# A two-layer adaLN MoE block: how routed token rows reach their expert tiles

## The chip, the cores and the metric

The kernel runs on one core of a Trainium2 chip. The metric is the device time of one execution in microseconds. The kernel before was timed in 3 runs: median 404.04 us (400.24 to 404.82).

## The reference, cut to what matters

2048 tokens of width 256 (4 samples of 512) go through two layers. Layer 1, to which the change belongs, computes for each token a shared SwiGLU and the sum of its two best experts out of 8, weighted by a softmax over those two:

```
x = x + _L0_ffn_ref(_L0_cond_ref(x, ...), ...)
h = _L1_cond_ref(x, cond_8, W_base, b_base, As, Bs)          # per sample linear + LoRA mix
shared = sum_i swiglu(h, sh_gate[i], sh_up[i], sh_down[i])    # 2 shared experts, F = 352
w, sel = top_k(softmax(h @ gate_w), 2);  w = w / sum(w)
routed = sum_e Wte[:, e] * swiglu(h, exp_gate[e], exp_up[e], exp_down[e])   # 8 experts
x = x + shared + routed
```

## The kernel before, in words

Every float32 operand is split into two float16 parts, high and low, and each product is made of three matmuls (PASSES). Layer 0 and the projection of layer 1 take the first 150 us; w1 (all expert weights) is loaded in 16 pieces meanwhile and split by ScalarE and GpSimd.

The shared experts of layer 1 are done densely, in 4 chunks of 512 tokens with ST = 6 tiles of the hidden width each, so 24 shared tiles. A shared tile is `gate_up(i)` on TensorE (12 matmuls of 512 columns, 6 for the last tile of a chunk), silu on ScalarE, product on VectorE, high part on ScalarE, low part on VectorE (`shared_act`, `shared_dve`). `down(c)` (72 matmuls of 256 columns) closes a chunk and `accumulate(c)` adds it to x1. EARLY = 18 of the shared tiles (chunks 0 to 2) run before the routed tiles, the rest after them. The dictionary DOWN says behind which shared tile each `down` stands: chunk 0 behind tile 7, chunk 1 behind tile 17, chunk 2 behind tile 19.

The routed experts work on tiles of 128 rows that belong to one expert. There are TILES = 39 of them, enough for any split of the 4096 token-expert pairs. The router (`take_logits`, `largest`, `second` at shared tile 2), the ranks within each expert (matmuls in `ranks()` at tile 4), `groups()` (tile 4) and `slots()` (tile 5) give for every token and choice k its slot, 0 to 39 x 128 - 1. All of it is VectorE work in between the shared tiles, in an order written out by hand.

To bring rows into slot order the kernel uses a table in HBM, `slot_rows`, of 39 x 128 rows of 1028 bytes (512 float16 of the token, high and low, and a 4-byte destination row). SP first fills it with zeros and dummy destinations (14 DMAs, line 359). GpSimd then scatters into it: for k = 0 and 1 and each of 16 token tiles one indirect DMA (line 449), 32 in all, with the destinations rewritten between the two halves (line 445). When all have landed, SP loads tile after tile (`load`, line 363) and its 128 destinations (line 372). TensorE turns the rows (line 1198), multiplies by gate and up (line 986), VectorE and ScalarE make the activation (lines 956, 608, 613, 959), TensorE turns and multiplies by down, ScalarE writes `yb` (line 619), and GpSimd puts the 128 results to their destinations in the HBM table `results` by an indirect DMA (line 458). In GpSimd's queue a put waits until the put before it has landed (line 455). TensorE's steps are software pipelined: in step s it turns the rows of tile s+2, does down for tile s-1, turns the activations of tile s, and does gate and up for tile s+2. Two row buffers alternate; s_ra counts the tiles whose rows are turned.

At the end SP waits for all puts (line 383), loads `results` in 8 DMAs and the two choices are weighted and added.

On TensorE the wait for s_idx at line 1123, in front of `down(0)`, protects bank 6, from which VectorE reads the ranks: `down` uses banks 4 to 7.

Of the kernel before, what the change touches and what calls it, by code (L numbers as in the profile page):

```python
# [22 lines left out]
P = 128  # L23
# [17 lines left out]
def build_program(nc, cond_row, cond_er, xT, x, wc, mask, bias0, router, w0, wbase, bias1, lora_a, lora_b,  # L41
# [29 lines left out]
    DOWN = {ST + 1: 0, EARLY - 1: 1, EARLY + 1: 2}  # L71
# [3 lines left out]
    ROW = 2 * D + 2  # L75
    w1_flat = w1.rearrange("p e w -> p (e w)")
    slot_rows = nc.dram_tensor("slot_rows", (TILES * P, ROW), F16).ap()

    results = nc.dram_tensor("results", (P + K_TOP * N, D), F32).ap()

    with ExitStack() as ctx:
# [6 lines left out]
        def flat(ap):  # L88
# [18 lines left out]
        zrow = sb("zrow", [P, ROW], F16)  # L107
# [23 lines left out]
        xs = xrow[:, :, 0:2 * D].rearrange("p t (a k n) -> p t a k n", a=2, k=KT)  # L131
        place = xrow[:, :, 2 * D:ROW].bitcast(I32)
# [27 lines left out]
        ids = sb("ids", [P, 2], I32)  # L160
# [25 lines left out]
            "s_zero",  # L186
# [48 lines left out]
            "s_scat",  # L235
# [35 lines left out]
        s_ids = [sem(f"s_ids{c}") for c in range(2)]  # L271
# [56 lines left out]
        def _(sp):  # L328
# [21 lines left out]
            sp.dma_start(wb_in[:], wbase).then_inc(sm["s_lw"], 16)  # L350
            for i in range(NP):
# [3 lines left out]
                if i == 0:  # L355
                    sp.wait_ge(sm["s_const"], 1)
# [5 lines left out]
            def load(i, par):  # L362
                sp.dma_start(rows[:, par], slot_rows[bass.ds(i * P, P), :]).then_inc(s_row[par], 16)

            def step(s, par):
                if known(s + 4):
                    sp.wait_ge(sm["s_ra"], s + 3)
                    load(s + 4, par)
                if known(s):
                    if again(s):  # L370
                        sp.wait_ge(s_put[par], landed(s - 2, par))
                    sp.dma_start(ids[:, par:par + 1].bitcast(F16),
                                 slot_rows[bass.ds(s * P, P), 2 * D:ROW]).then_inc(s_ids[par], 16)
# [10 lines left out]
            for c in range(B):  # L384
                for k in range(K_TOP):
                    at = P + k * N + c * S
# [10 lines left out]
        def _(pool):  # L397
# [11 lines left out]
            nc.gpsimd.memset(zrow[:, 0:2 * D], 0.0)  # L409
            nc.gpsimd.iota(zrow[:, 2 * D:ROW].bitcast(I32), [[0, 1]], base=0, channel_multiplier=1)  # L410
            nc.gpsimd.iota(place, [[P, NT], [0, 1]], base=P, channel_multiplier=1)
# [28 lines left out]
            pool.wait_ge(sm["s_zero"], 16 * (NP - 2))  # L440
            pool.wait_ge(sm["s_idx"], 1)
            for k in range(K_TOP):
                if k:
                    pool.wait_ge(sm["s_scat"], 16 * NT)
                    link(nc.gpsimd.iota(place, [[P, NT], [0, 1]], base=P + N, channel_multiplier=1))
                for t in range(NT):
                    if not k:
                        pool.wait_ge(sm["s_rows"], t + 1)
# [3 lines left out]
            for i in range(TILES):  # L452
                q = i % 2
                if i >= 1:
                    pool.wait_ge(s_put[1 - q], landed(i - 1, 1 - q))
# [179 lines left out]
        def _(dve):  # L635
# [282 lines left out]
            for i in range(EARLY):  # L918
# [8 lines left out]
                if i == 5:  # L927
                    slots()
# [388 lines left out]
```

## Time and profile before

| | |
|---|---|
| median of 3 timed runs | 404.04 us (400.24 to 404.82) |
| profiled execution, first to last instruction | 423.3 us |
| mean granted TensorE clock, share of 2.4 GHz | 0.941 |
| TensorE matmul busy | 371.6 us (88%) |
| VectorE busy | 255.6 us (60%) |
| ScalarE busy | 181.4 us (43%) |
| GpSimd busy | 150.8 us (36%) |
| DMA moved | 46.54 MB (HBM read 29.70, written 16.55) |
| row loads from slot_rows | 39 of 128.5 KB, 2.1 us to landing |
| puts of results | 39, 2.4 us to landing |

The profile is of one execution, which is not one of the timed runs. Its own time, as a timed run would give it, is not recorded: only its span is known, which is 19.2 us above the median of the timed runs. A timed run counts from outside the first and last instruction, the span between them. Busy shares are averages over stages with different limits.

### The profile page before, as it was taken

The numbers are of one execution on the slowest core, as the hardware profiler recorded it, in microseconds if no ns is written. First come the engines' busy times: TensorE is split into PE (matmuls) and PEld (weight loads), VectorE is DVE, ScalarE is ACT, GpSimd is POOL, SyncE is SP. The second block draws the span as 40 slices with busy tenths as digits, with TensorE's granted clock in tenths as the row PEclk, the third lists the DMA queues.
The fourth block names the chain that finished last, engine by engine and source line by source line (L and its number), as shares of the span: only waits on it lengthen the run. The fifth ranks groups of instructions, "written<-read, shape, count | busy, mean of one in ns | idle before, by whom it ended". The sixth has DMA issues, their size and how long they took to land.

```text
span 423.3 us, 8003 instructions
## 1 busy us (share of the span) xinstructions
PE 371.6 (88%) x2614; PEld 224.7 (53%) x2615; DVE 255.6 (60%) x566; ACT 181.4 (43%) x314; POOL 150.8 (36%) x128
## 2 busy tenths in 40 slices
PE   7789399999999999892325999999999999999993
PEld 2334254455454454460102466777777777775661
DVE  3996979998666637640113535565565565555475
ACT  5258426758466664430113413333333333332460
POOL 2646405543525520076770000223322223322444
PEclk9969889999999999997556999999999999999997
DMA  7925413663664500022221002232223222221952
GB/s 239 379 64 218 159 40 107 206 192 105 206 192 129 185 0 2 0 102 100 87 100 37 2 12 53 64 99 75 75 75 89 84 76 75 75 59 42 312 185 99
DMA packets 31894, 46.54 MB, mean 110 GB/s; under 512 B 9249, under 2 KB 23585, under 8 KB 31745
## 3 DMA queue, kind: packets, MB, share of 16 engines
q1 hardware_dynamic: 28464, 36.94, 28.8%
q0 software_dynamic: 3408, 9.33, 6.3%
q8 instruction: 13, 0.21, 0.2%
q14 instruction: 9, 0.07, 0.1%
HBM read 29.70 MB, written 16.55 MB: 109 GB/s over the span
## 4 chain that ended last, share of the span: by engine, by line
PE 62%; DVE 15%; another core or an unknown queue 8%; ACT 5%; DMA 4%; issue 3%; POOL 0%; SPq 0%; POOLq 0%; ACTq 0%; DVEq 0%
PE bank L986 52%; PE bank L1214 3%; PE bank L1128 2%; PE bank L1198 2%; DVE wacc L674 2%; DMA w1s<-results 2%; DVE prod L897 2%; DVE wacc L654 2%; DMA x<-wc 1%; DMA results<-yb,ids 1%; DVE x L885 1%; PE bank L1042 1%; ACT sil L585 1%; ACT acts L595 1%
## 5 line engine op out<-in xcount | busy, mean ns | idle before, releaser
L986 PE MATMUL bank<-hs,w1s 128*128 128x512 f16 x264 | 64.6, 400 | 26.7 <-issue 17.4
L986 PE MATMUL bank<-w0s,hs 128*128 128x512 f16 x384 | 87.6, 383 | 0.1
L458 POOL DMA_INDIRECT results<-yb,ids x39 | 37.4, 959 | 130.5 <-ACT yb L619 117.4
L986 PE MATMUL bank<-w1s,rT 128*128 x468 | 76.2, 313 | 1.5 <-DVE rT L950 1.5
L437 POOL TENSOR_TENSOR w1s<-piece,w1s 128x1360 f16<-128x1360 f32 x16 | 44.6, 2797 | 66.8 <-ACT piece L546 66.8
L810 DVE SCALAR_TENSOR_TENSOR x<-bank,coef,x 128x256 f32<-128x256 f32 x128 | 54.8, 477 | 19.0 <-PE bank L986 18.6
L986 PEld LDWEIGHTS bank<-w0s,hs 128*128 128x128 f16 x384 | 37.5, 99 | 43.3 <-issue 1.6
L986 PEld LDWEIGHTS bank<-hs,w1s 128*128 128x128 f16 x264 | 25.9, 102 | 61.6 <-issue 25.6
L986 PEld LDWEIGHTS bank<-w1s,rT 128*128 128x128 f16 x468 | 44.0, 98 | 22.0 <-issue 2.0
L986 PE MATMUL bank<-w1s,aT 128*128 (+1 forms) x351 | 44.8, 272 | 0.8 <-DVE aT L943 0.8
L613 ACT ACTIVATE ract<-prod 128x352 f16<-128x352 f32 x39 | 19.4, 497 | 58.4 <-DVE prod L956 57.4
L449 POOL DMA_INDIRECT slot_rows<-xrow,idx x32 | 31.0, 968 | 31.2 <-issue 31.2
L950 DVE COPY rT<-bank 128x256 f32<-128x256 f32 x39 | 16.5, 424 | 31.6 <-PE bank L986 12.5
L1128 PE MATMUL bank<-w1s,acts 128*128 128x256 f16 (+1 forms) x288 | 35.2, 273 | 0.4 <-DVE idx L867 0.4
L986 PEld LDWEIGHTS bank<-w1s,aT 128*128 128x128 f16 (+1 forms) x351 | 32.7, 98 | 4.5 <-issue 0.9
L959 DVE TENSOR_TENSOR ract<-prod,ract 128x352 f16<-128x352 f32 x39 | 20.5, 525 | 21.9 <-ACT ract L613 21.4
L585 ACT ACTIVATE sil<-bank 128x512 f32<-128x512 f32 (+1 forms) x24 | 14.2, 591 | 41.9 <-remote 34.5
L897 DVE SCALAR_TENSOR_TENSOR prod<-bank,sil 128x512 f32<-128x512 f32 (+1 forms) x24 | 16.5, 686 | 25.3 <-ACT sil L585 15.6
L1128 PEld LDWEIGHTS bank<-w1s,acts 128*128 128x128 f16 (+1 forms) x288 | 25.6, 97 | 10.4 <-issue 6.8
L608 ACT ACTIVATE sil<-bank 128x352 f32<-128x352 f32 x39 | 18.1, 463 | 29.9 <-PE bank L986 29.9
L543 ACT ACTIVATE w1s<-piece 128x1360 f16<-128x1360 f32 x16 | 21.3, 1330 | 13.2 <-DMA piece<-w 13.2
L902 DVE TENSOR_TENSOR acts<-prod,acts 128x512 f16<-128x512 f32 (+1 forms) x24 | 16.7, 697 | 16.0 <-ACT acts L595 14.6
(141 smaller groups left out, 463.6 us busy)
## 6 DMA issues: line engine op xcount, KB each, us to landing
piece<-w SPq DMA_DIRECT2D x16, 680.0 KB, 4.6
rows<-slot_rows SPq DMA_DIRECT2D x39, 128.5 KB, 2.1
slot_rows<-zrow SPq DMA_DIRECT2D x11, 385.5 KB, 6.0
w1s<-results SPq DMA_DIRECT2D x6, 512.0 KB, 8.3
x<-wc SPq DMA_DIRECT2D x4, 512.0 KB, 6.5
w1s<-xT SPq DMA_DIRECT2D x4, 512.0 KB, 7.0
w1s<-w SPq DMA_DIRECT2D x4, 512.0 KB, 9.7
x<-x SPq DMA_DIRECT2D x1, 2048.0 KB, 9.3
```

The costliest lines, as they stand in the source:

```text
L437: nc.gpsimd.tensor_tensor(w1s[:, LO, i * PIECE:(i + 1) * PIECE], piece[:, i % 2], w1s[:, HI, i * PIECE:(i + 1) * PIECE], ALU.subtract).the ...
L449: pool.indirect_dma_start(slot_rows, bass.IndirectOffsetOnAxis(idx[:, k, t:t + 1], 0), xrow[:, t], None).then_inc(sm["s_scat"], 16)
L458: pool.indirect_dma_start(results, bass.IndirectOffsetOnAxis(ids[:, q:q + 1], 0), yb[:, q], None).then_inc(s_put[q], 16)
L543: nc.scalar.activation(w1s[:, HI, i * PIECE:(i + 1) * PIECE], piece[:, i % 2], ACT.Copy, scale=SW).then_inc(sm["s_pchi"], 1)
L585: nc.scalar.activation(sil[0:M, p], gate, ACT.Silu, scale=1.0 / (SH1 * SW)).then_inc(sm["s_sil"], 1)
L608: nc.scalar.activation(sil[:, q, 0:F], bank[2 * q][:, 0:F], ACT.Silu, scale=1.0 / (SH1 * SW)).then_inc(sm["s_rsil"], 1)
L613: nc.scalar.activation(ract[:, q, HI], prod[:, q, 0:F], ACT.Copy).then_inc(sm["s_rhi"], 1)
L810: nc.vector.scalar_tensor_tensor(x1[:, t], bank[(n + a) % 4][:, h * D:(h + 1) * D], coef[:, t, e:e + 1], x1[:, t], ALU.mult, ALU.add).then ...
L897: nc.vector.scalar_tensor_tensor(prod[0:M, p], up, SA / (SH1 * SW), sil[0:M, p], ALU.mult, ALU.mult).then_inc(sm["s_prod"], 1)
L959: nc.vector.tensor_tensor(ract[:, q, LO], prod[:, q, 0:F], ract[:, q, HI], ALU.subtract).then_inc(sm["s_rlo"], 1)
L986: mm = nc.tensor.matmul(out_ap, l, r, start=(i == 0), stop=(i == len(terms) - 1))
L1128: mm = nc.tensor.matmul(bank[4 + q][:, 0:D], acts[0:SR[f], c % 2, f, a, q * P:(q + 1) * P], w_dn(b, f), start=(f == 0 and n == 0), stop=(f ...
```

## The change: what it does

The table `slot_rows` and everything around it go: its zero fill, the scatter, the tile loads and the id loads. The token rows are stored once, in token order, in `token_store` (2048 rows of 1024 bytes), by four DMAs on SP (`keep`). The map from slot to token, which is the inverse of the map that `slots()` gives, is made on chip. For each of the 32 entries n (choice k, token tile t) VectorE writes a one-hot row of the slot's position in its tile (`hot_lanes`, 128 columns, into hot_lo) and of its tile number (`hot_tiles`, 39 columns, times n + 2, into hot_hi), and one pass over all 32 x 39 makes the same with the token's lane. TensorE multiplies them up in 32 matmuls of 78 columns (`inverse`, bank 6), and `slot_tokens` turns the result into row_in (token row of each slot) and row_out (destination, a dummy row where the slot is empty). GpSimd fetches the rows of tile i by an indirect DMA (`fetch`), four tiles ahead of its step, and puts the results as before, without the wait for the put before. `down(0)` moves from behind shared tile 7 to behind tile 8, and `tile_experts` from VectorE's tile 6 to tile 8.

The core of the diff:

```diff
-    DOWN = {ST + 1: 0, EARLY - 1: 1, EARLY + 1: 2}
+    DOWN = {ST + 2: 0, EARLY - 1: 1, EARLY + 1: 2}
...
@@ SP
-                if i >= 2:
-                    first, end = ((i + n - 2) * TILES // (NP - 2) for n in range(2))
-                    sp.dma_start(slot_rows[first * P:end * P, :].rearrange("(i p) w -> p i w", p=P),
-                                 zrow[:].unsqueeze(1).to_broadcast([P, end - first, ROW])).then_inc(sm["s_zero"], 16)
...
-            sp.wait_ge(sm["s_scat"], 16 * K_TOP * NT)
-            load(0, 0)
-            load(1, 1)
-            run_tiles(sp, step, 4)
+                if i in (8, 12):
+                    keep(i // 4 - 2)
+
+            keep(2)
+            keep(3)
@@ GpSimd
-            for k in range(K_TOP):
...
-                    pool.indirect_dma_start(slot_rows, bass.IndirectOffsetOnAxis(idx[:, k, t:t + 1], 0),
-                                            xrow[:, t], None).then_inc(sm["s_scat"], 16)
-            for i in range(TILES):
...
+            pool.wait_ge(sm["s_tok"], 16 * B)
+            pool.wait_ge(sm["s_rowid"], 1)
+
+            def fetch(i):
+                if i >= 2:
+                    pool.wait_ge(sm["s_ra"], i - 1)
+                pool.indirect_dma_start(rows[:, i % 2], None, token_store,
+                                        bass.IndirectOffsetOnAxis(row_in[:, i:i + 1], 0)).then_inc(s_row[i % 2], 16)
+
+            def put(i):
+                pool.wait_ge(sm["s_ry"], i + 1)
+                pool.indirect_dma_start(results, bass.IndirectOffsetOnAxis(row_out[:, i:i + 1], 0),
+                                        yb[:, i % 2], None).then_inc(s_put[i % 2], 16)
+
+            for s in range(-4, TILES + 1):
+                if known(s + 4):
+                    fetch(s + 4)
+                if known(s - 1):
+                    put(s - 1)
@@ VectorE
-                nc.vector.tensor_copy(idx[:], st[:, 7:9]).then_inc(sm["s_idx"], 1)
+                link(nc.vector.tensor_copy(idx[:], st[:, 7:9]))
+                link(nc.vector.tensor_scalar(idx[:], idx[:], 7, None, ALU.arith_shift_right))
+                link(nc.vector.tensor_copy(slot_hi[:], idx[:].rearrange("p k t -> p (k t)")))
+                link(nc.vector.scalar_tensor_tensor(slot_lo[:], slot_hi[:], -float(P),
+                                                    st[:, 7:9].rearrange("p k t -> p (k t)"), ALU.mult, ALU.add))
+
+            def hot_lanes(k):
+                dve.wait_ge(sm["s_pclo"], NP)
+                for n in range(k * NT, (k + 1) * NT):
+                    nc.vector.tensor_scalar(hot_lo[:, n], lane16[:], slot_lo[:, n:n + 1], None, ALU.is_equal)
+
+            def hot_tiles():
+                for n in range(ENTRIES):
+                    ins = nc.vector.tensor_scalar(hot_hi[:, n, 1], tile16[:], slot_hi[:, n:n + 1], float(n + 2),
+                                                  ALU.is_equal, ALU.mult)
+                link(ins)
+                nc.vector.tensor_scalar(hot_hi[:, :, 0], hot_hi[:, :, 1], 0.0, lane[:, 0:1], ALU.is_gt,
+                                        ALU.mult).then_inc(sm["s_hot"], 1)
+
+            def slot_tokens():
+                dve.wait_ge(sm["s_inv"], 1)
...               (one copy from bank 6 and six operations of 39 columns)
+                nc.vector.tensor_scalar(row_in[:], row_f[:], 0.0, None, ALU.max).then_inc(sm["s_rowid"], 1)
...
                 if i == 5:
                     slots()
+                    hot_lanes(0)
                 if i == 6:
+                    hot_lanes(1)
+                    hot_tiles()
+                if i == 7:
+                    slot_tokens()
+                if i == 8:
                     tile_experts()
@@ TensorE
-                                pe.wait_ge(sm["s_idx"], 1)
+                                pe.wait_ge(sm["s_rowid"], 1)
...
+            def inverse():
+                pe.wait_ge(sm["s_hot"], 1)
+                for n in range(ENTRIES):
+                    mm = nc.tensor.matmul(bank[6][:, 0:2 * TILES], hot_lo[:, n],
+                                          hot_hi[:, n].rearrange("p a i -> p (a i)"),
+                                          start=(n == 0), stop=(n == ENTRIES - 1))
+                mm.then_inc(sm["s_inv"], 1)
...
+                if i == 7:
+                    inverse()
                 if i in DOWN:
                     down(DOWN[i])
```

Each of these calls stands behind the shared tile i of its engine's own order: VectorE's at i == 6 come behind `shared_dve(6)`, TensorE's `inverse()` behind `gate_up(7)`.

## Rows read from the trace of the kernel before

**Rows 1.** The page: span, and TensorE's busy tenths in 40 slices of 10.6 us.

```profile
span 423.3 us, 8003 instructions
...
PE   7789399999999999892325999999999999999993
```

**Rows 2.** Windows: stretch, length, busy us (x instructions) of PE, PEld, DVE, ACT, POOL, clock, DMA share, GB/s.

```profile
191.20:226.50 35.30, 9.29 (x25) 2.77 (x25) 3.89 (x6) 3.06 (x6) 22.09 (x24) 0.61 0.28 97
226.50:251.10 24.60, 24.59 (x138) 13.27 (x138) 11.38 (x18) 9.19 (x15) 0.00 (x0) 0.93 0.00 1
251.10:381.00 129.90, 128.37 (x1187) 99.83 (x1186) 74.84 (x192) 47.27 (x115) 34.51 (x36) 1.00 0.27 74
```

**Rows 3.** The chain of waits, in order of time: start us, us, what.

```profile
186.66 18.55 another core or an unknown queue
...
206.62 7.18 another core or an unknown queue
...
215.19 9.92 another core or an unknown queue
```

**Rows 4.** Timeline, 186 to 206: start us, us, engine, line, operation, tiles, [idle before <-releaser].

```profile
187.31 3.84 PE L986 MATMUL bank<-hs,w1s 128*128 128x512 f16 x17
...
202.31 0.42 DVE L912 SCALAR_TENSOR_TENSOR x<-bank,x 128x256 f32<-128x256 f32 x1 [13.74 <-remote]
...
205.24 0.60 ACT L585 ACTIVATE sil<-bank 128x512 f32<-128x512 f32 x1 [18.58 <-remote]
```

**Rows 5.** The table slot_rows: instructions, ns min/median/max, first and last start us; landing of its DMAs.

```profile
L363 SPq DMA_DIRECT2D rows<-slot_rows x39: 16/333/433, 223.4 to 370.4; - x39
...
L449 POOL DMA_INDIRECT slot_rows<-xrow,idx x32: 956/960/1168, 179.4 to 220.8; - x32
...
DMA to landing us min/median/max: 2.0/2.2/6.9
```

**Rows 6.** Timeline, 175 to 181: end of the slots, TensorE and VectorE around it.

```profile
175.45 2.76 PE L986 MATMUL bank<-hs,w1s 128*128 128x512 f16 x12 [0.63 <-DVE prod L897]
...
178.30 0.18 DVE L867 CAST idx<-st 128x32 int32<-128x32 f32 x1
178.41 0.69 DVE L897 SCALAR_TENSOR_TENSOR prod<-bank,sil 128x512 f32<-128x512 f32 x1
...
178.63 8.75 PE L1128 MATMUL bank<-w1s,acts 128*128 128x256 f16 x72 [0.41 <-DVE idx L867]
...
179.79 0.69 DVE L902 TENSOR_TENSOR acts<-prod,acts 128x512 f16<-128x512 f32 x1 [0.69 <-ACT acts L595]
```

**Rows 7.** Small VectorE operations: two rows of the timeline, one of the tile lbw.

```profile
169.18 0.23 DVE L924 CAST sel<-t 128x128 f16<-128x128 f32 x1
...
182.04 0.45 DVE L878 COPY te<-te 1x17 int32<-1x17 int32 x4
...
L776 DVE TENSOR_SCALAR lbw<-lb,ercol x4: 348/569/2698, 50.2 to 80.0; 128x256 f32<-128x256 f32 x4
```

**Rows 8.** Timeline: the ranks' matmuls of 128 columns.

```profile
169.53 1.00 PE L1157 MATMUL bank<-sel,ones 128*128 128x128 f16 x15
```

**Rows 9.** Windows after two holes, TensorE alone: stretch, length, busy us (x instructions), clock, DMA.

```profile
50.60:56.00 5.40, 5.37 (x35) 0.51 0.57 170
226.50:230.00 3.50, 3.49 (x9) 0.50 0.00 0
```

**Rows 10.** Timeline of a routed tile: results leave ScalarE, GpSimd puts them.

```profile
378.06 0.36 ACT L619 ACTIVATE yb<-bank 128x256 f32<-128x256 f32 x1
...
379.21 0.96 POOL L458 DMA_INDIRECT results<-yb,ids  x1 [2.29 <-ACT yb L619]
```

**Rows 11.** Timeline: the last result, its put, and the first load of the results.

```profile
387.07 0.38 ACT L619 ACTIVATE yb<-bank 128x256 f32<-128x256 f32 x1 [1.91 <-PE bank L986]
...
388.68 0.96 POOL L458 DMA_INDIRECT results<-yb,ids  x1 [1.78 <-DMA results<-yb,ids]
...
391.10 0.93 SPq L387 DMA_DIRECT2D yg<-results  x2
```

More of the change, by code:

```diff
@@ L74, in build_program @@
     G2 = G - 2
-    ROW = 2 * D + 2
+    ROW = 2 * D
+    DUMMY = 2 * P
+    ENTRIES = K_TOP * NT
     w1_flat = w1.rearrange("p e w -> p (e w)")
-    slot_rows = nc.dram_tensor("slot_rows", (TILES * P, ROW), F16).ap()
-    results = nc.dram_tensor("results", (P + K_TOP * N, D), F32).ap()
+    token_store = nc.dram_tensor("token_store", (N, ROW), F16).ap()
+    results = nc.dram_tensor("results", (DUMMY + K_TOP * N, D), F32).ap()
     with ExitStack() as ctx:
@@ L106, in build_program @@
         ones16 = sb("ones16", [P, P], F16)
-        zrow = sb("zrow", [P, ROW], F16)
+        lane16 = sb("lane16", [P, P], F16)
+        tile16 = sb("tile16", [P, TILES], F16)
+        lane = sb("lane", [P, 1], F32)
+        dummy = sb("spare", [P, TILES], F32)
+        slot_hi = sb("slot_hi", [P, ENTRIES], F32)
+        slot_lo = sb("slot_lo", [P, ENTRIES], F32)
+        inv = sb("inv", [P, 2, TILES], F32)
+        row_f = sb("row_f", [P, TILES], F32)
+        aux_f = sb("aux_f", [P, TILES], F32)
+        row_in = sb("row_in", [P, TILES], I32)
+        row_out = sb("row_out", [P, TILES], I32)
         rank_e = sb("rank_e", [P, E], F32)
@@ L129, in build_program @@
         warm = sb("warm", [P, 512], F16)
[L131 to L132 removed]
+        xs = xrow[:].rearrange("p t (a k n) -> p t a k n", a=2, k=KT)
         l0 = ExitStack()
@@ L159, in build_program @@
         acts = sb("acts", [P, 2, ST, 2, S], F16)
-        ids = sb("ids", [P, 2], I32)
+        hot_lo = yg0[:].rearrange("p k t d -> p (k t d)").bitcast(F16).rearrange("p (n m) -> p n m", n=ENTRIES)
+        hot_hi = wls[:].rearrange("p b a k d -> p (b a k d)")[:, 0:ENTRIES * 2 * TILES].rearrange(
+            "p (n a i) -> p n a i", n=ENTRIES, a=2)
         wc_in = x1[:].rearrange("p a b -> p (a b)").rearrange("p (g w) -> p g w", g=G)
@@ L185, in build_program @@
             "s_lw",
-            "s_zero",
+            "s_tok",
             "s_const",
@@ L234, in build_program @@
             "s_idx",
-            "s_scat",
+            "s_hot",
+            "s_inv",
+            "s_rowid",
             "s_gu",
@@ L270, in build_program @@
         s_row = [sem(f"s_row{c}") for c in range(2)]
-        s_ids = [sem(f"s_ids{c}") for c in range(2)]
         s_put = [sem(f"s_put{c}") for c in range(2)]
@@ L350, in _, with keep @@
             sp.dma_start(wb_in[:], wbase).then_inc(sm["s_lw"], 16)
+            def keep(c):
+                sp.wait_ge(sm["s_rows"], (c + 1) * TPB)
+                sp.dma_start(token_store[c * S:(c + 1) * S, :].rearrange("(t p) w -> p t w", p=P),
+                             xrow[:, c * TPB:(c + 1) * TPB]).then_inc(sm["s_tok"], 16)
             for i in range(NP):
@@ L385, in _ @@
                 for k in range(K_TOP):
-                    at = P + k * N + c * S
+                    at = DUMMY + k * N + c * S
                     sp.dma_start(yg[c][:, k], results[at:at + S, :].rearrange("(t p) d -> p t d", p=P)
@@ L438, in _ @@
                                         w1s[:, HI, i * PIECE:(i + 1) * PIECE], ALU.subtract).then_inc(sm["s_pclo"], 1)
-            pool.wait_ge(sm["s_zero"], 16 * (NP - 2))
-            pool.wait_ge(sm["s_idx"], 1)
-            for k in range(K_TOP):
[L443 to L448, printed above, removed]
-                    pool.indirect_dma_start(slot_rows, bass.IndirectOffsetOnAxis(idx[:, k, t:t + 1], 0),
-                                            xrow[:, t], None).then_inc(sm["s_scat"], 16)
-            for i in range(TILES):
-                q = i % 2
-                if i >= 1:
-                    pool.wait_ge(s_put[1 - q], landed(i - 1, 1 - q))
-                pool.wait_ge(s_ids[q], landed(i, q))
-                pool.wait_ge(sm["s_ry"], i + 1)
-                pool.indirect_dma_start(results, bass.IndirectOffsetOnAxis(ids[:, q:q + 1], 0),
-                                        yb[:, q], None).then_inc(s_put[q], 16)
+            pool.wait_ge(sm["s_tok"], 16 * B)
[6 more added lines that the diff above has]
+            def put(i):
+                pool.wait_ge(sm["s_ry"], i + 1)
+                pool.indirect_dma_start(results, bass.IndirectOffsetOnAxis(row_out[:, i:i + 1], 0),
[5 more added lines that the diff above has]
+                    put(s - 1)
             for t in range(NT):
@@ L537, in copy_rows @@
                     act.wait_ge(sm["s_rt"], t + 1)
-                    nc.scalar.activation(xrow[:, t, 0:2 * D], bank16[4 + t % 2][:, 0:2 * D],
+                    nc.scalar.activation(xrow[:, t], bank16[4 + t % 2][:, 0:2 * D],
                                          ACT.Copy).then_inc(sm["s_rows"], 1)
@@ L1172, in _ @@
                 if i == EARLY - 1:
-                    pe.wait_ge(sm["s_idx"], 2)
+                    pe.wait_ge(sm["s_idx"], 1)
                     places = experts(te[0:1, 0:5])
```

30 lines of the change are left out of this document (14 added, 16 removed).

## The prediction

> **What bounds the kernel now.** I read the page first, then the same span cut at the seams between phases, then the chain of waits through the one bad stretch, then that stretch instruction by instruction. TensorE is above nine tenths in nearly every slice, with one hole from slice 19 on [rows 1]. By stretches, the routed tiles (251.1 to 381) run at 128.4 busy of 129.9 us: 39 tiles at 3.33 us, bound by TensorE, and nothing done to their rows makes them shorter. The hole is 191.2 to 226.5: 9.3 us of TensorE work in 35.3, at a mean clock of 0.61 [rows 2]. The chain gives that time to "an unknown queue": 18.55 + 7.18 + 9.92 = 35.7 us [rows 3]. The scatter's 32 indirect DMAs run from 179.4 to 220.8 at 1.27 us or so each, so the hole lies inside the scatter [rows 5].
>
> But what TensorE does in the hole is shared gate and up work, which reads no scattered row. The reader should look at who is late. The shared gate tile's matmuls start at 187.31 and stream; ScalarE takes its result only at 205.24, "remote". VectorE takes a down result that was complete at 187.4 only at 202.31 [rows 4]. Outputs of TensorE alone arrive late, so this is no wait for rows. And the profiled span of 423.3 us [rows 1] is 19.3 us longer than the median of the timed runs (404.04), though a timed run must also hold what lies around the span. So at least 19.3 us of this profile are not in an ordinary run, and no other stretch has so much slack: the stages before and after stream at their matmul rate. I take the hole to be mostly an effect of recording while the scatter runs.
>
> The Trainium skill ("NOTIFIC — the notification-queue block", section Overflow: three behaviours) says that the block that writes trace records pushes back on the engines rather than lose one inside it; by that rule the hole belongs to the recording. The late arrivals agree with it, but no row shows a record being written.
>
> **The kernel before without the hole.** From 187.31 TensorE owes shared tiles 8 to 17: eight of 12 matmuls and two of 6, 108 in all. Twelve undisturbed ones take 2.6 us start to start (2.76 with the last one's drain [rows 6]), so 23.4; the down projection of chunk 1 takes 8.75 like that of chunk 0 [rows 6]. It would be ready for routed tile 0 at 187.3 + 23.4 + 8.8 = 219.5. The rows are there later: the first loads issue at 223.4 and land 2.2 us on, 225.6 [rows 5]. So an ordinary run starts the tiles at 225.6, not 251.1: its span is about 423.3 - 25.5 = 397.8, and 404.04 leaves 6.2 us around it, which is plausible. It also says what the change can win there: TensorE's wait for rows is **6.1 us**, not 35.
>
> **The change, part by part.** *Removed, on the path:* the scatter and the two first loads, worth those 6.1 us. The clock may also sag in this wait: a restart after a hole runs 3.5 to 5.4 us at the lower level, 1.2 GHz [rows 9], each costing half of itself. The wait is shorter than the holes there, so 0 to 2, I take 1. *Removed, off it:* 14 zero-fill DMAs, 39 row loads and 39 id loads on SP. SP ends no wait in the tiles, and the pieces of w1 are hidden under TensorE's steady stream; nothing. *Moved:* down(0) goes from behind shared tile 7 to behind tile 8, and the table of experts two tiles later; the latter had room under down(0) and has it still.
>
> *Added on VectorE, before anything else can go on.* TensorE's queue now reads gate_up(7), inverse, gate_up(8), down(0). Gate_up(7) ends at 178.2 [rows 6]. The inverse waits for s_hot, and behind it stand gate_up(8) and down(0), which before started at 178.63. s_hot needs, in VectorE's order:
> - the slots, whose last cast ends at 178.48 [rows 6], and three more linked small operations at 0.2: 179.1
> - hot_lanes(0): 16 comparisons, 128 columns, f16, with a scalar read from memory. No such operation is in the trace. Below: four 17-element copies without waits take 0.45 together, 0.077 apart. Above: a 128-column cast takes 0.23, and a 256-column float32 operation with such a scalar 0.35 undisturbed [rows 7]. I take 0.15, between the pace of the small ones and half of the larger: 2.4
> - shared_dve(6), product, ScalarE's copy and difference: 178.41 to 180.48, 2.1 us [rows 6]
> - hot_lanes(1): 2.4
> - hot_tiles: 32 comparisons of 39 columns, same price, 4.8, and one pass over 1,248 elements, 1.4 at one element per cycle as the wide rows pace (the 128-column cast bounds it below at 0.3)
> s_hot at 179.1 + 2.4 + 2.1 + 2.4 + 4.8 + 1.5 = **192.3** (187.0 with 0.077 throughout, 197.5 with 0.23). TensorE idles 14 us (9 to 19), from 178.2.
>
> The Trainium skill ("VectorE: DVE Perf Modes", the errata section's cycle table and the tier table) gives 58 cycles and a quarter of the columns for a 16-bit operation of this kind: an estimate of 0.094 us for the lanes and, at full length, 0.101 for the tiles. By it the 64 comparisons take 6.2 us where I have 9.6, and the result would be 3.4 us better.
>
> *Added on TensorE:* 32 matmuls of 78 columns with a weight load each. Fifteen of 128 columns take 1.00 us [rows 8], so 2.0 for 32. Then gate_up(8) 2.6 and down(0) 8.75. The restart is after the longest hole TensorE has in this order, so 2.0 more for the lower clock (1 to 2.7) [rows 9]. slot_tokens (7 small operations, 1.4 us) hides under gate_up(8), which is nearly twice as long even at the full clock; without that cover it would hold down(0) by its 1.4. Both are done at 192.3 + 2.0 + 2.6 + 8.75 + 2.0 = 207.7. Before, they are done at 187.3 + 2.6 = 189.9. **Delay: 17.8 us** (11.5 to 23.4). All that follows on TensorE, tiles 9 to 17 and down(1), shifts by it: the routed tiles start at 219.5 + 17.8 = 237.3, with rows long there (row ids near 197, two gathers at 1.27 us each and 2.4 us to land).
>
> *Added on POOL:* a gather per tile beside the put. The last put issues at 388.68 and what waits for it goes on at 391.10, so 2.4 us to land [rows 11]. A put starts about 0.8 us after its data (378.42 to 379.21) and holds the queue 0.96 [rows 10]; back to back they are 1.27 apart, two are 2.5 of the 3.33 us of a tile. Fetch s+4 stands ahead of put s-1, and its rows are wanted two tiles (6.7 us) later: it has about 3 us to spare. Nothing. *Removed at the end:* put 38 waits no longer for put 37 to land. Its data is there at 387.45, so it could go at 388.2 instead of 388.68 [rows 11]: 0.5 us won, on the path to the last loads.
>
> **Sum:** +17.8 - 6.1 - 0.5 - 1 = +10.2 us, so 404.04 + 10 = **414 us** (bounds: +11.5 - 6.1 - 0.5 - 2 = +3 and +23.4 - 6.1 - 0.5 = +17). In its own profile, if the scatter's hole goes with the scatter, the span would be about 397.8 + 10 = 408: shorter than 423.3, while the time gets longer.
>
> **Rivals.**
> - *The hole is real in full.* Then the tiles start at 251.1 in ordinary runs too, and at 237.3 after: 13.8 us and 0.5 faster, 390. For it: the profile as it stands. Against it: 423.3 against 404.04. Chance 0.13.
> - *It is real in part.* At most 6.2 us of it can be (then nothing lies around the span). The change wins these too: 414 - 6 = 408 at that end, 411 halfway. Chance 0.17.
> - *The comparisons cost less, or overlap.* At 0.077 us each and a quick restart the delay is 11.5 and the result +3, 407; should shared_dve(6) and the slots also run ahead of my times, the sum reaches zero. For it: unlinked small operations do overlap [rows 7]. The point from which it decides: s_hot before about 184 makes the change faster. Chance 0.10.
> - *POOL becomes the bound of the tiles.* If the 0.8 us before a put is work, not waiting, two indirect DMAs take 2 x 1.75 = 3.5 us per tile against 3.33: 0.17 x 39 = 7 us more, 421. Against it: 1.27 apart in the scatter. Chance 0.08.
> - The forecast, 0.52.
>
> About 1% (4 us) is what a measurement here can tell from no change. Faster by over 1%: the first rival 0.13, and 0.06 from the tails of the second and third: 0.19. Within 1%: half of the second, some of the third and the low tail of the forecast: 0.20. Slower: 0.61. The range goes from 399 to 420: it takes in the bounds of the forecast up to +16 and the second and third rival, and leaves out the real hole and the far ends of POOL's case.
>
> **What would show it.** In the profile after: TensorE idle for some 14 us from 178, ended by the pass that closes the comparisons; the 64 comparisons spaced by about 0.15 us; down(0) ending near 207 instead of 187.3; no "remote" waits of tens of us near 190 to 226; the first routed transposes near 237, with no wait for rows; tiles at 3.33 us; a span near 408. Wrong if s_hot comes before 184, if the tiles' pace is over 3.4, or if the timed run falls below 400 with such a profile, which would make the hole real.

## The result, and the profile after

The changed kernel takes **408.02 us** in the median (406.98 to 408.93, 4 runs) against 404.06 before: ratio 1.0139, interval 1.0099 to 1.0179, so 4.0 to 7.2 us slower and 5.6 in the middle; the two medians taken alone differ by 4.0. The forecast was 414, slower, in a range of 399 to 420. The profiled run has a span of 406.4 us, 17 us *less* than the profile of before, and takes longer than the kernel before in ordinary runs. So the two spans must not be subtracted, and the first thing to read is why.

The page of the kernel after, span and TensorE's busy tenths, the partners of [rows 1]:

```profile
span 406.4 us, 7813 instructions
...
PE   7978399999999999932999989999999999999992
```

The hole is now 13 us and sits earlier. Next, windows of the kernel after: stretch, length, busy us (x instructions) of PE, PEld, DVE, ACT, POOL, then clock, DMA share, GB/s. The fourth answers to the last of [rows 2].

```profile
176.90:190.30 13.40, 0.06 (x2) 0.06 (x3) 12.49 (x73) 1.11 (x2) 0.00 (x0) 0.63 0.00 0
190.30:204.60 14.30, 14.30 (x117) 9.87 (x118) 6.63 (x23) 4.73 (x6) 2.11 (x2) 0.87 0.07 21
204.60:234.20 29.60, 29.48 (x169) 15.58 (x167) 13.87 (x22) 11.03 (x18) 0.00 (x0) 1.00 0.00 1
234.20:363.30 129.10, 127.57 (x1177) 99.14 (x1177) 73.68 (x191) 46.79 (x113) 71.32 (x73) 1.00 0.23 74
```

TensorE does nothing for 13.4 us while VectorE is busy for 12.5 of them. The tiles run as before, although GpSimd's busy time there is doubled, from 34.5 [rows 2] to 71.3 us. The timeline of the kernel after shows what VectorE does, and who stands behind it (compare [rows 6]):

```profile
176.96 0.18 DVE L871 CAST idx<-st 128x32 int32<-128x32 f32 x1
...
177.83 2.69 DVE L881 TENSOR_SCALAR yg<-lane,slot_lo 128x128 f16<-128x128 f16 x16
180.43 0.68 DVE L931 SCALAR_TENSOR_TENSOR prod<-bank,sil 128x512 f32<-128x512 f32 x1
...
182.42 2.69 DVE L881 TENSOR_SCALAR yg<-lane,slot_lo 128x128 f16<-128x128 f16 x16
185.02 4.56 DVE L886 TENSOR_SCALAR wls<-tile,slot_hi 128x39 f16<-128x39 f16 x32
189.61 0.57 DVE L889 TENSOR_SCALAR wls<-wls,lane 128x1248 f16<-128x1248 f16 x1
...
190.25 2.26 PE L1208 MATMUL bank<-wls,yg 128*128 128x78 f16 x32 [13.38 <-DVE wls L889]
...
192.31 3.66 PE L1026 MATMUL bank<-hs,w1s 128*128 128x512 f16 x12
...
195.81 8.75 PE L1168 MATMUL bank<-w1s,acts 128*128 128x256 f16 x72
...
204.49 7.80 PE L1026 MATMUL bank<-hs,w1s 128*128 128x512 f16 x34
```

TensorE stood idle for 13.38 us in front of the inverse, released by the last pass of the comparisons, with gate_up(8) and down(0) queued behind it, as forecast.

The kernel before, profiled a second time, has no hole in the scatter. Its timeline in the same stretch:

```profile
175.12 8.75 PE L1128 MATMUL bank<-w1s,acts 128*128 128x256 f16 x72 [0.41 <-DVE idx L867]
183.81 23.78 PE L986 MATMUL bank<-hs,w1s 128*128 128x512 f16 x108
207.42 8.75 PE L1128 MATMUL bank<-w1s,acts 128*128 128x256 f16 x72
222.69 0.58 PE L1198 MATMUL bank<-ident,rows 128*128 128x128 f16 x4 [6.52 <-DMA rows<-slot_rows]
223.94 3.09 PE L986 MATMUL bank<-w1s,rT 128*128 x12 [0.67 <-DVE rT L950]
```

108 shared matmuls stream in 23.8 us through the scatter, and the wait is for the rows: 6.52 us, then a first gate and up at the lower clock, 3.09 us where it takes 1.96 later. This is the profile to compare with.

The stages ahead of the routing vary by some 4 us from execution to execution in all these kernels, the code being the same. So I cut every profile at four points: the cast of the slots (idx), TensorE's first turn of routed rows, its last one, and the end. In us:

| profile | idx at | idx to first rows | tiles | last rows to end | span |
|---|---|---|---|---|---|
| before, first profile | 178.30 | 72.86 | 125.36 | 46.75 | 423.3 |
| before, second | 174.80 | 47.90 | 126.67 | 46.72 | 396.1 |
| before, third | 176.29 | 48.56 | 127.16 | 48.76 | 400.8 |
| after | 176.96 | 57.24 | 125.34 | 46.91 | 406.4 |
| scatter aside | 175.18 | 41.31 | 125.36 | 49.56 | 391.4 |
| no scatter | 176.49 | 41.30 | 125.36 | 47.23 | 390.4 |
| half the entries | 176.57 | 52.37 | 125.36 | 46.91 | 401.2 |
| down(0) first | 175.21 | 48.98 | 125.35 | 46.91 | 396.4 |
| wide comparisons | 178.75 | 55.63 | 125.34 | 46.90 | 406.6 |
| both | 175.36 | 48.55 | 125.35 | 46.95 | 396.2 |
| last put waits | 178.78 | 56.64 | 125.35 | 46.90 | 407.7 |
| late tokens | 178.71 | 45.45 | 125.34 | 46.91 | 396.4 |

After against the second profile of before: +9.3 before the tiles, -1.3 in them (the lower clock behind the wait is gone), +0.2 behind. Against the third: +8.7, -1.8, -1.9. A run's time is its span plus 1.7 to 1.8 us in the kernel before and 2.1 to 2.2 in the changed one. Together +8.6 and +5.4. The timed ratio says 5.6, near the third profile, but its interval and the medians leave 4.0 to 7.2 open, and a close relative of the change (experiment 8) measured 1.018, some 7 us. The two profiles and the timed runs agree on slower, and on no single size better than that.

### The profile page after: what moved, and what is told of

The parts are those of the page before. It is cut to its first block, busy times and chain, and to the rows that moved or that the text cites. A ratio compares the mean times of both kernels' runs of the same rounds, so it can differ in the third digit from the quotient of the medians.

```text
span 406.4 us, 7813 instructions
## 1 busy us (share of the span) xinstructions
PE 368.2 (91%) x2646; PEld 226.6 (56%) x2647; DVE 265.1 (65%) x641; ACT 181.8 (45%) x314; POOL 159.2 (39%) x136
## 4 chain that ended last, share of the span: by engine, by line
PE 74%; DVE 16%; ACT 3%; issue 3%; DMA 1%; POOL 0%; POOLq 0%; ACTq 0%; SPq 0%; DVEq 0%
PE bank L1026 59%; PE bank L1168 6%; PE bank L1265 3%; PE bank L1249 2%; DVE wacc L678 2%; DVE wacc L658 2%; DVE prod L931 1%; DVE yg L881 1%; DMA x<-wc 1%; DVE x L919 1%; PE bank L1082 1%; DVE wls L886 1%; ACT acts L599 1%; PE bank L1097 1%; ACT hs L479 1%
## 5 line engine op out<-in xcount | busy, mean ns | idle before, releaser
L1026 PE MATMUL bank<-w0s,hs 128*128 128x512 f16 x384 | 86.7, 381 | 0.0
L451 POOL DMA_INDIRECT rows<-token_store,row_in x39 | 37.9, 971 | 102.0 <-PE bank L1249 63.0
L1026 PE MATMUL bank<-hs,w1s 128*128 128x512 f16 x264 | 60.0, 383 | 0.7 <-DVE prod L931 0.6
L456 POOL DMA_INDIRECT results<-yb,row_out x39 | 38.5, 987 | 37.1 <-ACT yb L623 37.1
L1026 PE MATMUL bank<-w1s,aT 128*128 (+1 forms) x351 | 44.8, 272 | 0.8 <-DVE aT L983 0.8
L599 ACT ACTIVATE acts<-prod 128x512 f16<-128x512 f32 (+1 forms) x24 | 15.1, 629 | 34.6 <-DVE prod L931 34.6
```

The lines of the kernel that those rows point to most:

```text
L451: pool.indirect_dma_start(rows[:, i % 2], None, token_store, bass.IndirectOffsetOnAxis(row_in[:, i:i + 1], 0)).then_inc(s_row[i % 2], 16)
L456: pool.indirect_dma_start(results, bass.IndirectOffsetOnAxis(row_out[:, i:i + 1], 0), yb[:, i % 2], None).then_inc(s_put[i % 2], 16)
L599: nc.scalar.activation(acts[0:M, c % 2, f, HI], prod[0:M, p], ACT.Copy).then_inc(sm["s_ahi"], 1)
L1026: mm = nc.tensor.matmul(out_ap, l, r, start=(i == 0), stop=(i == len(terms) - 1))
```

## The experiments

**1. The kernel before, again** (no edit).

> The kernel before, unchanged, profiled once more. Theory A (the hole of 191 to 226 us belongs to the recording): the timed runs stay at 404, and a profile that has the hole has a time of its own of some 425 us; a profile without it has a span near 402 (after's span is 2.2 us under its time) and starts its routed tiles near 230 instead of 251. Theory B (the hole is real in every run): the hole of 35 us is there again and the run's own time is 404 with a span of 402, which would need 20 us less elsewhere.

401.58 us in 10 runs against 401.16 in the 19 runs beside it, ratio 1.0004 (0.9966 to 1.0041); the profiled run took 397.83 and its span is 396.1. The rows are above: no hole, tiles from 222.69 where theory A had 230, span 396.1 where it had 402. Theory B falls: the 35 us are no part of an ordinary run. But theory A, as I had put it, falls too: this execution was recorded as well, through the same scatter, without a hole. So the same kernel was profiled a third time.

> The kernel before once more, for its profile alone. Theory A', which the second profile left (the hole of the first profile is a rare event and no part of ordinary runs): TensorE streams through the scatter, waits 6 to 7 us for the first rows and runs 3 to 7 us at the lower clock behind it. Theory B' (holes of varying length come in ordinary runs too, and make the 6 us of spread): a hole of 1 to 6 us inside the scatter in a run whose time is near the median.

402.52 us, span 400.8. It waits for the rows again and for nothing in the scatter:

```profile
214.78 2.88 PE L1128 MATMUL bank<-w1s,acts 128*128 128x256 f16 x22
224.85 0.59 PE L1198 MATMUL bank<-ident,rows 128*128 128x128 f16 x4 [7.19 <-DMA rows<-slot_rows]
226.10 3.34 PE L986 MATMUL bank<-w1s,rT 128*128 x12 [0.67 <-DVE rT L950]
```

Theory A': 7.19 us of wait and a slow start behind it, no hole of any length, at the median time. The record gives the span of 60 more executions of this kernel, these two profiles among them; the longest is 403.9 us. The first profile's hole was one execution's; what made it is open.

**2. The scatter without anyone waiting for it.**

```diff
+    aside = nc.dram_tensor("aside", (TILES * P, ROW), F16).ap()
...
-            sp.wait_ge(sm["s_scat"], 16 * K_TOP * NT)
+            sp.dma_start(results[P:P + K_TOP * N, :]..., zrow[...]...).then_inc(sm["s_res"], 16)
+            sp.wait_ge(sm["s_res"], 16)
+            sp.wait_ge(sm["s_zero"], 16 * (NP - 2))
+            sp.wait_ge(sm["s_pclo"], NP)
+            sp.wait_ge(sm["s_idx"], 1)
...
-                    pool.indirect_dma_start(slot_rows, ...
+                    pool.indirect_dma_start(aside, ...
```

> The kernel before, with all 32 scatters issued as before but into a table that nobody reads; the tile loads read the zero-filled table and don't wait for the scatter (outputs are not the reference's: all routed rows are zeros and their results go to dummy rows; one 4 MB zero fill of the results table is added on SP after the last piece, where DMA is idle). So the scatter's load on the chip stays and only the wait for its rows goes. Theory A: the wait was 6.1 us, so 404 - 6 = 398. Theory B (real hole, tiles start when TensorE is through with its shared work): the wait was nothing, 404. If the wait was longer than I reckoned because the scatter also slows TensorE by about 4 us: 400 to 402, since that slowing stays.

394.36 us against 401.16, ratio 0.9843 (0.9771 to 0.9914): 6.3 us less by the ratio, on the first chip's 404 that is 397.7. In the timeline down(1) and the first rows now touch, with the 108 shared matmuls as long as before:

```profile
184.19 23.78 PE L994 MATMUL bank<-hs,w1s 128*128 128x512 f16 x108
207.80 8.75 PE L1136 MATMUL bank<-w1s,acts 128*128 128x256 f16 x72
216.49 0.40 PE L1206 MATMUL bank<-ident,rows 128*128 128x128 f16 x4
217.55 1.96 PE L994 MATMUL bank<-w1s,rT 128*128 x12 [0.67 <-DVE rT L958]
```

The wait for rows, with the clock behind it, is all that a perfect replacement of the scatter could win in this stretch.

**3. No scatter at all.** The same, and the loop of line 442 left out.

```diff
...
-            for k in range(K_TOP):
...
-                    pool.indirect_dma_start(slot_rows, bass.IndirectOffsetOnAxis(idx[:, k, t:t + 1], 0),
-                                            xrow[:, t], None).then_inc(sm["s_scat"], 16)
```

> As the one before, and the 32 scatters themselves left out too (outputs are not the reference's). Theory A: same as with the scatter aside, 398 (within 1). If the scatter slows TensorE in ordinary runs: lower than the one before by that, 4 us if it explains the 4.1 us between my span without a hole plus 2.2 (400) and 404. Theory B: 404 - 35 = 370.

391.78 us, ratio 0.9745 (0.9683 to 0.9807). Up to the tiles it equals the one before to 0.01 us (41.30 and 41.31), and in the tiles too. So the scatter slows nothing on TensorE. The medians still differ by 2.6 us, where theory A allowed 1. The two intervals overlap, so this may be noise; in the profiles 2.3 us lie behind the tiles (49.56 and 47.23), not in front of them. The chain of waits there, first with the scatter aside, then without (start us, us, what):

```profile
351.27 4.17 DMA results<-yb,ids
...
355.71 2.72 DMA results<-yb,ids
...
359.97 7.92 DMA w1s<-results
```

```profile
352.58 4.15 DMA results<-yb,ids
...
357.00 2.74 DMA results<-yb,ids
...
361.28 6.96 DMA w1s<-results
```

Both wait for one put to land after 4.2 us before the next may go; the reload of the results lasts 7.9 us in one and 7.0 in the other. Why a scatter that ended 130 us earlier should lengthen it no run shows; these are one profile each.

**4. Half the entries.** In hot_tiles and in inverse the loop is halved, and `hot_lanes(1)` goes (cut to these lines):

```diff
-                for n in range(ENTRIES):
+                for n in range(NT):
...
-                    hot_lanes(1)
...
-                    at = DUMMY + k * N + c * S
+                    at = DUMMY + c * S
```

> The changed kernel with the one-hots and the inverse for choice k = 0 alone: 16 lane comparisons, 16 tile comparisons and 16 matmuls less, the last pass over half (outputs are not the reference's; second-choice slots stay empty and both choices are read from the first's results; the tiles do the same work). Theory (TensorE waits for VectorE's comparisons, nothing hides them): s_hot comes 2.6 + 2.3 + 0.3 = 5.2 us earlier and the inverse is 1.1 us shorter, so the routed tiles start 6.3 us earlier, at 228, and the time is 408 - 6.3 = 402 (401 to 403). Rival (the loss is elsewhere: the gathers, or contention): 408, unchanged.

403.31 us beside 401.16, ratio 1.006 (1.0029 to 1.009), which against 1.0139 is 3.2 us better, not 6.3, with intervals that leave about 1 to 5 open. Its profile is sharper:

```profile
184.86 1.22 PE L1207 MATMUL bank<-wls,yg 128*128 128x78 f16 x16 [8.38 <-DVE wls L889]
185.88 4.83 PE L1025 MATMUL bank<-hs,w1s 128*128 128x512 f16 x12
190.55 8.75 PE L1167 MATMUL bank<-w1s,acts 128*128 128x256 f16 x72
```

The inverse starts 8.3 us behind the cast instead of 13.3, 5.0 earlier as reckoned (5.2), and is 1.0 shorter. But gate_up(8) takes 4.67 us from its start to the next one's, where it took 3.50 in the change: the clock came back at 190.1 here and 194.1 there, so more of TensorE's work now lies at 1.2 GHz. 5.00 + 1.04 - 1.17 = 4.87, the table's 57.24 - 52.37. The direction is as expected and the rival (unchanged) falls; a fifth of the gain went back into the clock, which I had left out.

**5. Order alone: down(0) first.**

```diff
-    DOWN = {ST + 2: 0, EARLY - 1: 1, EARLY + 1: 2}
+    DOWN = {ST + 1: 0, EARLY - 1: 1, EARLY + 1: 2}
...
-                                pe.wait_ge(sm["s_rowid"], 1)
+                                pe.wait_ge(sm["s_slots"], 1)
...
-                if i == 7:
+                if i == 9:
+                    pe.wait_ge(sm["s_acc"], 3)
                     inverse()
...
-                if i == 7:
+                if i == 9:
                     slot_tokens()
```

> The changed kernel with the order on TensorE alone altered: down(0) stands behind shared tile 7 again (it waits for the slots only), the inverse behind gate_up(9), slot_tokens behind shared_dve(9). The comparisons and all else as changed. Theory (the loss is TensorE standing in its queue behind the inverse): the hole of 13.4 us goes; down(0) runs 177 to 186, gate_up(8) to 188.4, and gate_up(9) waits for product 7, which comes when the comparisons are through at 190 to 191. Then the inverse, 2 us. The routed tiles start about 4 + 2 us after an undisturbed TensorE (41.4 us behind the cast of the slots, by the kernel before profiled again), so near 177 + 47.5 = 224.5 instead of 234.2: 408.0 - 9.7 = 398 on the first chip, and against the kernel before 0.990 to 0.995. Rival (VectorE's 10 us block TensorE wherever they stand): no more than 3 us better than the change, ratio 1.006.

400.97 us, ratio 0.9979 (0.9931 to 1.0026): 1.6% below the change's ratio by moving three calls. The first rows come 48.98 us behind the cast (expected 47.5). Level with the kernel before, as its interval says. The middle lies above the expected 0.990 to 0.995; the rival's 1.006 lies outside the interval and falls. Its timeline shows what is left:

```profile
176.20 8.75 PE L1171 MATMUL bank<-w1s,acts 128*128 128x256 f16 x72 [1.07 <-DVE slot_lo L875]
184.88 2.76 PE L1029 MATMUL bank<-hs,w1s 128*128 128x512 f16 x12
189.10 2.76 PE L1029 MATMUL bank<-hs,w1s 128*128 128x512 f16 x12 [1.46 <-DVE prod L934]
191.71 1.34 PE L1211 MATMUL bank<-wls,yg 128*128 128x78 f16 x32
194.02 2.76 PE L1029 MATMUL bank<-hs,w1s 128*128 128x512 f16 x12 [0.98 <-DVE prod L934]
197.72 1.47 PE L1029 MATMUL bank<-hs,w1s 128*128 128x512 f16 x6 [0.94 <-DVE prod L934]
201.25 10.96 PE L1029 MATMUL bank<-hs,w1s 128*128 128x512 f16 x50 [2.06 <-DVE prod L934]
```

One wait of 13.4 has become five of 1 to 2 us, four of them for VectorE's product of a shared tile, late behind accumulate(0), tile_experts and slot_tokens. The clock stays up: behind these five waits the trace has no stretch at 1.2 GHz. And the inverse takes 1.34 us at 2.4 GHz, against 2.26 in the change.

**6. Wide comparisons in the change's order.**

```diff
...
+                nc.vector.tensor_tensor(hot_lo[:, some], lane16[:].unsqueeze(1).to_broadcast([P, NT, P]),
+                                        lo16[:, some].unsqueeze(2).to_broadcast([P, NT, P]), ALU.is_equal)
...
+                link(nc.vector.tensor_tensor(hot_hi[:, :, 0], tile16[:].unsqueeze(1).to_broadcast([P, ENTRIES, TILES]),
+                                             hi16[:].unsqueeze(2).to_broadcast([P, ENTRIES, TILES]), ALU.is_equal))
+                link(nc.vector.tensor_tensor(hot_hi[:, :, 1], hot_hi[:, :, 0],
+                                             entry16[:].unsqueeze(2).to_broadcast([P, ENTRIES, TILES]), ALU.mult))
```

> The changed kernel with its order, and the comparisons done by four wide float16 operations instead of 64 small ones: lanes in two of 2048 elements, tiles in one of 1248 and one product of 1248, then the same last pass. At two elements per cycle they take 2 x 1.1 + 2 x 0.7 = 3.6 us and two small casts 0.3, against 2.7 + 2.7 + 4.6 = 10.0; at one per cycle 4.3 + 2.6 + 0.3 = 7.2. Theory: s_hot and everything behind it move by the difference, 6.1 (or 2.8) us earlier, one for one: ratio to the kernel before 1.0139 - 0.015 = 0.999 (or 1.007). Rival (s_hot is not what ends the wait): 1.014.

409.15 us, ratio 1.0157 with an interval of 1.0071 to 1.0243, which resolves nothing between 1.007 and 1.014. The profile does:

```profile
184.13 2.29 DVE L889 TENSOR_TENSOR yg<-lane,lo 128x2048 f16<-128x2048 f16 x1
186.33 1.46 DVE L894 TENSOR_TENSOR wls<-tile,hi 128x1248 f16<-128x1248 f16 x1
187.82 1.46 DVE L896 TENSOR_TENSOR wls<-wls,entry 128x1248 f16<-128x1248 f16 x1
```

The 800 elements between 1,248 and 2,048 cost 0.83 us, about one element per ns. That is the pace of float32 in the same trace (352 elements in 0.53 us, 512 in 0.69), and not twice that. The comparisons shrink from 9.9 to 7.5 us with two small casts in front, the inverse starts 2.1 us earlier behind the cast, gate_up(8) gives 0.5 back to the clock, and the first rows come 1.6 us earlier (55.63). Of my two cases the slow one happened, 2.1 us where I had 2.8. The rival (the comparisons are not what ends the wait) falls by the profile, not by the time.

**7. Both.**

> Both: the order of the first and the wide comparisons of the second. VectorE's extra work while down(0) runs is then 4 to 7 us and little of it is left to block TensorE; the inverse's 2 us stay. Routed tiles 43.4 to 45 us behind the cast of the slots, against 47.9 before (with the lower clock behind it) and 57.2 as changed: 5 to 7 us faster than the kernel before, ratio 0.983 to 0.988. Rival (some cost of the gathers in the tiles, hidden so far by the later start): ratio above 0.99.

398.79 us, ratio 0.9931 (0.9889 to 0.9973): faster than the kernel before, less than expected. 48.55 us to the first rows instead of 43.4 to 45. Two things keep them late. Three waits for products stay (0.50, 0.94 and 2.06 us), because what holds VectorE behind down(0) is no longer the comparisons. And behind the last of them TensorE runs for a while at 1.2 GHz. Windows of this trace, then of experiment 5's, TensorE alone: stretch, length, busy us (x instructions), clock, DMA share, GB/s:

```profile
199.30:215.20 15.90, 15.90 (x66) 0.89 0.06 19
```

```profile
201.30:215.50 14.20, 14.20 (x66) 1.00 0.07 21
```

The same 66 matmuls stand behind the same two waits (0.94 and 2.06 us) in both, and take 1.7 us more here. So waits this short can still cost clock, in one execution and not in the other, and this took back most of what the wide comparisons had won. The ratio alone would suit the rival (a cost of the gathers in the tiles, above 0.99), but the tiles last 125.35 us as without gathers: it falls.

**8. The last put waits again.**

```diff
             def put(i):
+                if i == TILES - 1:
+                    pool.wait_ge(s_put[1 - i % 2], 16 * ((i - 1) // 2 + 1))
                 pool.wait_ge(sm["s_ry"], i + 1)
```

> The changed kernel, with the last of the 39 puts waiting again until the one before it has landed, as every put did in the kernel before. In my prediction the dropped wait was worth 0.5 us. Three profiles of the kernel before and of the one with the scatter aside show 46.7, 48.7 and 49.5 us from the last row transposes to the end, where the change shows 46.9: the wait seems to cost nothing when the put before lands after 2.4 us and 2 to 3 when it takes 4. Theory C (the waiting chain of puts at the end is 0 to 3 us of the kernel before, and its spread): the changed kernel gets 0.5 to 2 us slower in the median, ratio to the kernel before 1.015 to 1.019, with runs up to 411. Rival (late landings come from the scatter and its table, not from the waiting): no change, 1.014.

409.76 us, ratio 1.018 (1.0122 to 1.0239), against 1.0139: inside both theories' reach. In its profile the put before landed early, the last put went 0.5 us later than in the change (11.69 and 11.21 us behind the last turn of rows), and the end did not move (46.90 and 46.91). The chain of waits says why. In the second profile of the kernel before the end hangs on the last puts:

```profile
358.79 2.46 DMA results<-yb,ids
...
361.52 2.41 DMA results<-yb,ids
```

In the change it hangs on TensorE's last shared work, and the puts are done in time:

```profile
372.65 8.59 PE bank L1168 x72
381.24 2.71 PE bank L1026 x12
```

In this experiment's profile it hangs on the same work of TensorE, so 0.5 us on a put could not show. That the wait costs 2 us when a put lands late is seen only in the kernel before and in experiments 2 and 3. Inconclusive on the time.

**9. Late tokens: the order that the waits point to.** Against experiment 7, first TensorE's inverse, then two of VectorE's calls, then a wait inside `down`, in front of its third bank:

```diff
-                if i == 9:
+                if i == 16:
+                    pe.wait_ge(sm["s_acc"], 3)
                     inverse()
...
-                if i == 9:
+                if i == 17:
                     slot_tokens()
-                if i == 8:
+                if i == 13:
                     tile_experts()
...
+                        if c == 1 and q == 2:
+                            pe.wait_ge(sm["s_rowid"], 1)
```

> The kernel with down(0) first and wide comparisons, and three moves more: the inverse behind gate_up(16), slot_tokens behind shared_dve(17) (down(1) waits for it in front of its third bank only), tile_experts behind shared_dve(13). So none of VectorE's 1.6 and 2.1 us stands right behind down(0). Routed tiles about 44.8 us behind the cast of the slots (48.6 in the version before it, 47.9 and 48.6 in two profiles of the kernel before, 57.2 as changed), with rows in place: 4 us better than the version before it, ratio to the kernel before 0.982 to 0.987. Rival (the lost time is VectorE's 7.5 us of comparisons behind down(0), not the late order of the rest): 48 us, ratio 0.993 as that one.

**397.04 us** against 401.88, ratio **0.9864** (0.9805 to 0.9923): the best of all, 1.4% below the kernel before and 2.7% below the change. First rows at 45.45 us behind the cast (expected 44.8), 3.1 earlier than in experiment 7; one wait for a product is left. More than half of the 3.1 is the 1.7 us of lower clock that experiment 7's profile has and this one has not; the rest is the shorter waits. The two gathers start while down(1) is running, and the first rows are there in time, nothing standing between down(1) and them:

```profile
188.38 5.35 PE L1038 MATMUL bank<-hs,w1s 128*128 128x512 f16 x24
195.41 17.42 PE L1038 MATMUL bank<-hs,w1s 128*128 128x512 f16 x78 [1.68 <-DVE prod L943]
212.66 1.34 PE L1222 MATMUL bank<-wls,yg 128*128 128x78 f16 x32
...
215.34 8.88 PE L1182 MATMUL bank<-w1s,acts 128*128 128x256 f16 x72
224.16 0.40 PE L1264 MATMUL bank<-ident,rows 128*128 128x128 f16 x4
```

## Why the prediction was right, point by point

**The hole.** Right that ordinary runs don't have it (experiment 1, twice), and the span without it, 397.8, lies between the two later profiles, 396.1 and 400.8. Wrong in the reason: "an effect of recording while the scatter runs" should show in every profile, and two of three lack it. The rule that I quoted from the Trainium skill ("NOTIFIC — the notification-queue block", Overflow) may still name how an engine can be held; no run here shows it at work, and two recordings of the same scatter show nothing held. It changed no term of the sum. The 6.2 us that I left around the span were wrong too: they are 1.7 to 1.8, and the rest, 4.4 us, is spread between executions.

**The wait for rows.** Forecast 6.1, measured 6.52 and 7.19 in two profiles, and 6.6 to 7.3 as the difference to the scatter aside in the table. Right.

**The clock behind that wait.** I took 1 us from 0 to 2. Measured 1.3 and 1.8 in the tiles. Within the bounds, above what I took.

**The delay from TensorE's queue.** Forecast 17.8 us, measured 57.24 - 41.31 = 15.9. Part by part: from the cast's start to the inverse 13.3 (forecast 14.0, from 178.3 to 192.3). The comparisons were spaced by 0.163 us for lanes (2.60 for 16, 177.83 to 180.43) and 0.143 for tiles (4.59 for 32), where I had 0.15 for both; the last pass took 0.57 where I had 1.4. That pass is the term that was sized worst: a float16 tensor_scalar with a plain step took 0.57 us for 1,248 elements, and 0.40 for 624 in experiment 4. The inverse 2.06, as forecast. Gate_up(8) 3.50 and down(0) 8.68, of which 0.9 is the lower clock; with what the clock added to the inverse (2.06 against 1.34) 1.6 to 1.7, where I had 2.0 on top of an inverse that I had taken for full speed but priced at 2.0, which is what it takes at 1.2 GHz. (The low bound was also added up wrongly: 0.077 us throughout gives 187.6, not 187.0.) Experiments 4, 5 and 9 show that it is this wait that costs: shorten it and the first rows come earlier, move it away from down(0) and 8.3 us of it are gone (experiment 5).

By the Trainium skill ("VectorE: DVE Perf Modes", the errata section's cycle table) the estimates were 0.094 and 0.101 us for the two kinds. The trace disagrees: 0.163 and 0.143. The tier table of the same page gives a 16-bit tensor_tensor two elements per cycle. It does not list an operand that is repeated by a step of 0; experiment 6 had one, and kept the float32 pace.

**The last put.** Forecast 0.5 us. It goes 1.0 to 2.7 us earlier relative to the last turn of rows (11.21 against 12.16 and 13.86), and its worth at the end is 0 in one profile of before and 1.9 in another. I had taken the landing of a put from a single row, 2.4 us; in the third profile the put before the last took 4.2. Nor is the put still on the path afterwards, as I had it: in the change TensorE's own work ends last (experiment 8), which caps the gain. This and the delay carry the miss: 17.8 against 15.9, 0.5 against about 2, 1 against 1.3 to 1.8, 6.1 against 6.5 to 7.2. From 10.2 these take 1.9, 1.4, 0.6 and 0.7, which leaves 5.6, and the 0.4 us that lie outside the span bring 6.0; measured 5.6. So close a fit is luck: it takes the last put from the third profile of before. With the second, where the put was worth nothing, the parts add up to 8.6.

Direction and mechanism were forecast, the size was not: +10 forecast, +4 to +7 measured, because the delay was taken 1.9 us too long and nearly every gain too small.

**Gathers and GpSimd.** Right that they cost nothing: the tiles last 125.34 us with them, against 125.36 in experiments 2 and 3, which have no gather and wait for no scatter, though GpSimd issues two indirect DMAs per tile. The rival of POOL as the bound falls. So does the zero fill as a hidden cost: nothing in the stages ahead got shorter beyond their own spread.

**The rivals.** Hole real in full: no. Real in part: no on TensorE (41.30 against 41.31 us with and without the scatter). Comparisons cheaper or overlapping: somewhat, by 0.7 us. The expected span of 408 after: 406.4.

## What to carry to other kernels

Taking work off one engine's critical wait is worth only the wait that it ends, here 6.5 us of a scatter that lasted 43; look at the first instruction that needs the data, not at the length of the transfer. The replacement's cost is set by where its wait stands in the queue of the bounding engine: 13 us of VectorE work cost TensorE 16 in front of down(0) and 7.7 behind it (experiment 5); made wide and spread out later, they cost 4.1 (experiment 9). Before you subtract two spans, profile the old kernel again: one profile in three here had 25 us that no timed run has.

## What the runs showed that I had not expected

- One execution of the kernel before in which only TensorE's outputs arrived late for 35 us, while GpSimd scattered; two others of the same program without it. Its cause is open.
- A put of 128 rows lands after 2.4 us, nearly always; single ones take longer, and which ones changes from one execution to another. The put before the last took 2.5 us in the second profile of the kernel before and 4.2 in the third.
- A shorter hole can leave more work at the lower clock: with 8.4 us of idling (experiment 4) the 12 matmuls behind the inverse took 4.7 us, with 13.4 us they took 3.5. And waits of 0.94 and 2.06 us were followed by 3.4 us at 1.2 GHz in experiment 7, by none in experiment 5.
- A float16 tensor_tensor on VectorE with an operand repeated by a step of 0 kept the pace of float32 (2,048 in 2.3 us); a float16 tensor_scalar with a scalar from memory took 0.57 us over 1,248 elements and 0.40 over 624.
